# Storing a relative-position bias whole and skewing it from memory to memory, head by head

**Trace summary.** The page is one execution under the profiler, slowest core; times in us unless marked ns, Lnnn a source line. Parts: engine busy times, 40 slices in busy tenths (PEclk is TensorE's granted clock), DMA queues, the critical chain, the costliest instruction groups (busy, mean ns, idle before and its releaser), DMA issues. The chain is left out here.

```text
span 3779.3 us, 49865 instructions
## 1 busy us (share of the span) xinstructions
PE 3407.0 (90%) x16274; PEld 2719.4 (72%) x16274; DVE 1949.6 (52%) x3088; ACT 1705.6 (45%) x2243; POOL 1937.0 (51%) x1158
## 2 busy tenths in 40 slices
PE   1798999998998989989989939999999999999998
PEld 0576676666666766766667628888888888888887
DVE  1367566665674665656656734344434443444343
ACT  1266465564674574655646732232223322333232
POOL 0377566575775675665757833333433343234321
PEclk9999999999999999999999969999999999999999
DMA  4454344353443443443534351111111111111110
GB/s 126 92 118 104 87 110 125 71 140 73 96 119 74 113 106 83 110 122 71 140 73 96 73 159 32 44 31 41 37 47 31 39 39 47 31 39 39 47 31 16
DMA packets 127098, 290.30 MB, mean 77 GB/s; under 512 B 33968, under 2 KB 58800, under 8 KB 125816
## 3 DMA queue, kind: packets, MB, share of 16 engines
q1 hardware_dynamic: 121140, 268.85, 29.2%
q10 hardware_dynamic: 5776, 19.17, 1.9%
HBM read 163.52 MB, written 35.96 MB: 53 GB/s over the span
## 5 line engine op out<-in xcount | busy, mean ns | idle before, releaser
L472 POOL TENSOR_TENSOR p_lo<-probs,p_hi 120x900 fp32r<-120x900 f32 (+1 forms) x512 | 1087.6, 2137 | 559.2 <-ACT p_hi L545 485.0
L630 DVE CUSTOM_DVE_ANT_0 st<-st,bias 120x900 f32<-120x900 f32 x512 | 562.2, 1105 | 385.6 <-PE st L732 383.5
L645 DVE TENSOR_TENSOR probs<-st,bias 120x900 f32<-120x900 f32 (+1 forms) x512 | 556.4, 1091 | 193.2 <-PE st L755 152.1
L1099 ACT ACTIVATE g<-h_ps,b_col 128x360 f32<-128x360 f32 x320 | 179.5, 561 | 1024.7 <-PE h_ps L1280 1024.7
L542 ACT ACTIVATE probs<-probs 120x900 f32<-120x900 f32 (+1 forms) x512 | 485.8, 949 | 287.8 <-DVE probs L645 272.3
L1177 DVE TENSOR_TENSOR h_lo<-g,h_hi 128x360 fp32r<-128x360 f32 x320 | 191.1, 597 | 748.5 <-ACT h_hi L1104 748.5
L545 ACT ACTIVATE p_hi<-probs 120x900 fp32r<-120x900 f32 (+1 forms) x512 | 490.4, 958 | 47.0
L1280 PE MATMUL h_ps<-parts_hi,w_hi 128*128 128x360 f32 x1280 | 418.4, 327 | 4.9 <-issue 4.9
L1280 PE MATMUL h_ps<-parts_hi,w_lo 128*128 128x360 f32 x1280 | 419.5, 328 | 0.0
L1280 PE MATMUL h_ps<-parts_lo,w_hi 128*128 128x360 f32 x1280 | 417.1, 326 | 0.0
L1294 PE MATMUL y_ps<-w_hi,h_hi 128*120 128x512 f32 x960 | 386.6, 403 | 17.7 <-DVE h_lo L1177 17.7
(11 more groups left out here) (99 smaller groups left out, 5433.1 us busy)
## 6 DMA issues: line engine op xcount, KB each, us to landing
bias<-skew SPq DMA_DIRECT2D x256, 210.9 KB, 4.8
w_qk<-qk_weights SPq DMA_DIRECT2D x64, 512.0 KB, 6.1
q_hi<-q_hi SPq DMA_DIRECT2D x128, 225.0 KB, 3.9
x_lo<-x_t SPq DMA_DIRECT2D x32, 450.0 KB, 6.7
k_hilo<-k_padded SPq DMA_DIRECT2D x64, 225.0 KB, 2.8
k_hi<-k_padded SPq DMA_DIRECT2D x64, 225.0 KB, 4.6
k_hilo<-qk_lo SPq DMA_DIRECT2D x64, 225.0 KB, 5.2
q_lom<-qk_lo SPq DMA_DIRECT2D x64, 225.0 KB, 5.1
```

Of the source, the lines that this page charges most:

```text
L472: nc.gpsimd.tensor_tensor(p_lo[0:m, s % LO_RING], probs[0:m, s % FULL_RING], p_hi[0:m, s % HI_RING].bitcast(F32), ALU.subtract).then_inc(l ...
L630: nc.vector.tensor_tensor_reduce(a, a, window(h, TILE, top), 1.0, -3e38, ALU.add, ALU.max, maxima[:, t:t + 1]).then_inc(maxed, 1)
L645: nc.vector.tensor_tensor(halves(probs[0:m, s % FULL_RING, :]), ring[HELD["S", s]][0:m, :, 0:HALF], window(h, m, top), ALU.add).then_inc(b ...
```

**Starting point.**

| what | value |
| --- | --- |
| time, median of 3 runs | 3788.81 us |
| time of the profiled execution | 3781.0 us |
| its span | 3779.3 us |
| busy share of the span: PE, DVE, ACT, POOL | 90%, 52%, 45%, 51% |
| 45 to 106 us: busy time of PE, DVE, ACT, POOL | 0.00 us each |
| 45 to 106 us: DMA share, rate | 0.27, 46 GB/s |
| 115 to 150 us: PE busy | 31.98 of 35.00 us |

**Computes.**

```python
q = heads(x_seq @ w_q + b_q); k = heads(x_seq @ w_k + b_k); v = heads(x_seq @ w_v + b_v)
bias = (dist_bias[dist_idx] + dir_bias[dir_idx]).transpose(2, 0, 1)   # (8, 900, 900)
scores = jnp.einsum('bhid,bhjd->bhij', q, k) / jnp.sqrt(jnp.float32(DK))
attn = jax.nn.softmax(scores + bias[None], axis=-1)
ctx = jnp.einsum('bhij,bhjd->bhid', attn, v)
attn_out = _layer_norm(ctx @ w_o + b_o + x_seq, ln1_g, ln1_b)
out = _layer_norm(gelu(attn_out @ w1 + b1) @ w2 + b2 + attn_out, ln2_g, ln2_b)
```

**Patch.** The table `u` is stored to device memory as it is, in one transfer, in `prepare`. The skewed rows are then written from there to `skew`, one transfer for each head, by the queue of SyncE within the attention: heads 0 to 2 each ahead of the load of its bias and with a wait for the store, heads 3 to 7 after the packing of head 0. From the second head on the loads of bias wait for all eight stores. In `prepare`, x is loaded and split ahead of the weights of v.

```diff
             @block.sync
...
                 with sp.Fori(0, KC) as k:
+                    sp.dma_start(x_lo[:, bass.ds(k, 1)].rearrange("p a n -> p (a n)").bitcast(F32),
+                                 dram["x_t"][bass.ds(k * P, P), 0:S]).then_inc(first_x_landed, 16)
+                with sp.Fori(0, KC) as k:
                     sp.dma_start(wv[:, 1, bass.ds(k, 1)].rearrange("p a n -> p (a n)").bitcast(F32),
                                  dram["w_v"][bass.ds(k * P, P), :]).then_inc(raw_landed[2], 16)
-                with sp.Fori(0, KC) as k:
-                    sp.dma_start(x_lo[:, bass.ds(k, 1)].rearrange("p a n -> p (a n)").bitcast(F32),
-                                 dram["x_t"][bass.ds(k * P, P), 0:S]).then_inc(first_x_landed, 16)
 
                 sp.wait_ge(u_copied, NCH)
-
-                for w in range(GRID):
-                    sp.dma_start(dram["skew"][:, w].rearrange("h (r c) -> h r c", c=GRID),
-                                 u_view[:, :, GRID - 1 - w:2 * GRID - 1 - w]).then_inc(skew_stored, 16)
-                sp.wait_ge(skew_stored, 16 * GRID)
+                sp.dma_start(dram["u"], u_sb[:, :]).then_inc(u_stored, 16)
+                sp.wait_ge(u_stored, 16)
...
+        def store_skew(eng, h):
+
+            rows = bass.AP(dram["u"].tensor, h * (UROWS * UCOLS) + GRID - 1, [[UCOLS, UROWS], [-1, GRID], [1, GRID]])
+            eng.dma_start(dram["skew"][h].rearrange("w (r c) -> r w c", c=GRID), rows).then_inc(skew_stored, 16)
...
                 load_weights(0, 0)
                 load_weights(1, 0)
                 for h in range(BIAS_RING):
+                    store_skew(sp, h)
+                    sp.wait_ge(skew_stored, 16 * (h + 1))
                     load_bias(h)
                 for i in range(2):
                     sp.wait_ge(qk_ready, i + 1)
                     load_weights(i, 1)
                 pack_upper(0, 0)
                 pack_lower(0, 0)
+                for h in range(BIAS_RING, NH):
+                    store_skew(sp, h)
 
                 def image(b, has_next):
                     for h in range(NH):
...
+                        if 0 < h < NH - 2:
+
+                            sp.wait_ge(skew_stored, 16 * NH)
                         if 0 < h < NH - 2 or has_next and h:
                             sp.wait_ge(biased, b * STEPS + TILES * h)
                             load_bias({NH - 2: 2, NH - 1: 0}.get(h, h + 2))
```

More of the change, by code:

```diff
@@ L86, in prepare @@
         u_copied = sem("u_copied")
-        skew_stored = sem("skew_stored")
+        u_stored = sem("u_stored")
         x_hi_done = sem("first_x_hi")
@@ L92, in prepare @@
         constant_step = sem("constant_step")
-        u_view = u_sb[:, :].rearrange("h (r c) -> h r c", c=UCOLS)
         with nc.Block() as block:
@@ L128, in _ @@
                                              ACT.Copy).then_inc(w_hi_done, 1)
-                act.wait_ge(raw_landed[2], 16 * KC)
-                nc.scalar.activation(wv[:, 0], wv[:, 1].bitcast(F32), ACT.Copy).then_inc(w_hi_done, 1)
                 act.wait_ge(first_x_landed, 16 * KC)
@@ L133, in _ @@
                     nc.scalar.activation(x_hi[:, k], x_lo[:, k].bitcast(F32), ACT.Copy).then_inc(x_hi_done, 1)
+                act.wait_ge(raw_landed[2], 16 * KC)
+                nc.scalar.activation(wv[:, 0], wv[:, 1].bitcast(F32), ACT.Copy).then_inc(w_hi_done, 1)
                 act.wait_ge(w_lo_done, 2 * PAIRS)
@@ L151, in _ @@
                                                 qk_split[:, c, i, 0].bitcast(F32), ALU.subtract).then_inc(w_lo_done, 1)
+                for k in range(KC):
+                    dve.wait_ge(x_hi_done, k + 1)
+                    nc.vector.tensor_tensor(x_lo[:, k], x_lo[:, k].bitcast(F32), x_hi[:, k].bitcast(F32), ALU.subtract)
                 dve.wait_ge(w_hi_done, n + 1)
@@ L154, in _ @@
                                         ALU.subtract).then_inc(w_lo_done, 1)
-                for k in range(KC):
-                    dve.wait_ge(x_hi_done, k + 1)
-                    nc.vector.tensor_tensor(x_lo[:, k], x_lo[:, k].bitcast(F32), x_hi[:, k].bitcast(F32), ALU.subtract)
             @block.gpsimd
@@ L239, in attention @@
         small_landed = sem("small_landed")
+        skew_stored = sem("skew_stored")
         bias_landed = [sem(f"bias_landed{n}") for n in range(BIAS_RING)]
@@ L1323, in build @@
 def build(nc, dram, images=IMAGES):
+    dram["u"] = nc.dram_tensor("u", (NH, UROWS * UCOLS), F32, kind="Internal").ap()
     with ExitStack() as ctx:
```

**Effect.** New time over old: 0.9824, so faster.

The changed kernel takes 3721.53 us (median of 4 runs, 3715.19 to 3724.66) against 3788.47 us (median of 4, 3781.09 to 3791.18): a ratio of 0.9824, 95% interval 0.9805 to 0.9843, or some 67 us less.

What follows compares the result with a forecast made beforehand. The attention was taken to be bound by the preparation's block, ended by the skewed store. Starting 51 us earlier, less some 23 us of TensorE waiting for head 1's packing, gave 28 us faster: 3761 us, range 3730 to 3808.

Steps and rivals of the forecast that it cites:

- The first bias: In the attention's start: one store and one load bring it by about 76 us, wanted near 84 us.
- TensorE waits some 23 us: At head 1: its packing, wanted at 137 us, lands near 160 us, so TensorE waits some 23 us.
- 4.66 ns a piece: Skewed store, moved into the attention's queue: old store's 70.51 us over 15,120 pieces, giving 8.8 us for a head's 1,890.
- 44 us for the five later stores: SyncE's queue in the attention: five more stores, 44 us, stand ahead of the packing of head 1.
- Issue of the packing: SyncE's queue: packing of head 1 is issued at 149 us, after the five stores, and landed near 160 us.
- the three rounds of store, landing and bias: Start of the attention: store (8.8), landing (3, estimated) and bias issue (2.2), three times, last until 99 us.
- 51 us for the earlier start: End of preparation: the attention's first transfer comes at 54.6 us against 105.96 us, 51 us earlier.
- the forecast gain: Whole kernel: earlier start of 51 us less TensorE's wait of 23, 28 us faster, about 3761 us.
- the 18.2 us that the split weights took to land: End of preparation: their store, issued at 34.69 us and 18.2 us under way, ends the block at about 53 us.
- the change of block: Between preparation and attention: from the block's end at about 53 us to the first transfer at 54.6 us.
- The rival that I named: Moved stores: memory-to-memory pieces take 9.3 ns, delaying head 1's packing 70 us more, about 3831 us; chance of slower 0.24.
- 6.5 ns a piece: Moved stores: the piece cost at which the gain is used up, 28 us more over 15,120 pieces.

**Why the prediction was wrong.**

**The main cause of the measured outcome.** Before the change everything waited for a store of 15,120 pieces of 120 bytes, issued from 29.88 us for 70.51 us, and the attention's first transfer came at 105.96 us. Changed, it comes at 47.23 us, and the stores that were moved into the attention stop nothing: the first scores of head 1 come 59.79 us earlier (128.74 against 188.53 us), and TensorE is busy 39.79 of the first 45 us and 45.62 of the next 50 us, as before. The larger part is the move: with the new store left in the preparation the first transfer comes at 82.65 us, 35.4 us later than with the move, and the kernel takes 3758.14 us, 37 us more. The other 23.3 us of the earlier start are there without the move, by the new store's other source and shape.

**What held.** The preparation's store set the start of the attention; with it gone the store of the split weights sets it (issued at 34.91 us and landed 11.4 us later, with the first transfer at 47.23 us). The first bias was forecast in time, and was: its load was issued at 58.81 us and takes about 4.7 us to land, and it was used at 75.85 us. The order of x and the weights of v brings nothing (3723.58 us with that part undone).

**The step that failed: "TensorE waits some 23 us" for the packing of head 1.** It waited 0. I had put the packing of head 1 behind all eight stores in SyncE's queue and let it land 23 us after its use. The chain was the right one, and its terms were too long; above all I took the 4.66 ns a piece of the old store for the new one (44 us for the five later stores). The two stores differ in source (memory, not on-chip memory) and in shape (1,890 pieces of one head, not 504 of eight), and I had a row of neither. Measured: 2.69 ns a piece where the eight were issued in a row (40.73 us), and as much for the five later stores of the changed kernel (25.37 us for 9,450 pieces). Even for the old store 4.66 ns was an average over a stretch with the store of the split weights beside it; from 55 to 95 us, without it, a packet took 4.1 ns. Issue of the packing was forecast at 149 us and began at 111.15 us. The 38 us between are: 18 us of the five stores (25.8 us from the first to the packing, in place of 44), 11 us of the three rounds of store, landing and bias (80.41 - 47.23 = 33.2 us with the loads ahead of them, in place of 44.4; a store and its landing, which I had put at 3 us without a row, took 8.2 to 9.3 us together in place of 11.8), 1 us of the packing of head 0 and the weights, and 7.4 us of an earlier start.

**The step that was too small: 51 us for the earlier start.** It was 58.7 us. Of the 39 us between the forecast gain (51 less 23, 28 us) and the measured one (67 us) the wait that did not come makes 23 and the start 7.7; some 8 are left, of which the profiled spans, 65.8 us apart, show 7 (under "The rest"). I carried over the 18.2 us that the split weights took to land while the old store ran beside them. Without it they took 11.4 us, which is 6.8 us; the change of block after it took 0.9 us (34.91 + 11.4 = 46.3 to 47.23) in place of my 1.7. With the new store beside it in the preparation the same transfer took 14.5 us. The Trainium skill's "DMA: Bandwidth & Descriptors", section "Queues, rings and completion order", says that a DMA engine serves in turn the queues that have work for it. By that rule two queues delay each other, and the traces agree that far: 11.4 us alone, 14.5 and 18.2 us beside a store.

**The rival that I named.** It said that a piece copied from memory to memory takes longer than one from on-chip memory, and so delays the packing of head 1 until the gain is used up. The mechanism is real: with the five later stores issued twice the packing began 20.1 us later, TensorE waited 14.84 us for it, and the kernel took 3738.95 us. But it needed 6.5 ns a piece, and the piece became cheaper.

**The rest.** Of the 65.8 us between the two profiled spans 59.8 are there at head 1 of the first image, 1.1 more than the earlier start of 58.7. The other 6 come later: the last image's last value tile is 63.9 us earlier (1903.7 against 1967.6 us). They are no more than what one execution differs by from another: with the weights of v put back ahead of x, the first scores of head 1 came at 128.73 us, as with the change, and the profiled span was still 3730.0 us, 16.5 us longer. That the change brings them is not shown.

**Left open.** Why a piece is cheaper. The source alone, with the thirty transfers kept, brought it from 4.66 to 3.50 ns in one run, and one transfer per head to 2.69. The Trainium skill's "DMA: Bandwidth & Descriptors", section "Why a DMA increments its semaphore by 16 and not by 1", says that a transfer runs on the largest number of engines, up to 16, that divides the outermost sizes of both sides. That would be 8 engines for 8 heads and 9 for 63 rows; an estimate by that rule takes 3.50 to 3.50 x 8/9 = 3.11 ns, less of a drop than to the 2.69 measured. The traces agree with the counts, if each transfer leaves one packet more for each engine that works on it: 240 packets beyond the pieces for the thirty transfers from memory by shift, eight each, and 72 for the eight by head, nine each. That such a packet stands for an engine is not shown. The engine count does not explain the source: both stores by shift have the same sizes, and yet the one from on-chip memory kept the engines busy 24.7% of the time where it ran alone, the one from memory 56.4%. Nor was the old store tried within the attention, so it is not shown that 4.66 ns a piece would have made TensorE wait 23 us there.

**What to carry to other kernels.**

A store that a block waits for costs its whole length; the same store in a queue within the next stage costs only what of it reaches past the first use of whatever stands behind it in that queue. Write that use down for each transfer behind it: here the slack was about 4 us behind a store chain of over 60 us, and five more stores turned it into a wait of 15 us. Do not take the cost of a piece from a transfer with another source and another shape, and do not take the landing time of one transfer from a stretch in which another ran beside it.

**What was not expected of the hardware.**

The time for which SyncE's queue is held is not in proportion to the pieces of the transfer: a single store of 1,890 pieces was issued in 0.88 us at 49.49 us, while five in a row took 25.37 us, 5.1 us each. The first copy of packing behind them took 5.57 us to issue, against 0.79 us in the kernel before. So a long issue in the timeline can be the wait for what was issued before. The 70.51 us for the thirty transfers of the kernel before look like such a wait too: the first four were issued in 4.46 us, and the same thirty with memory as their source in 52.95 us.
